# Graph layers in fp32 halves: turning the next unit's rows after value product 8 instead of 6

**Profiler page.** How to read it: one execution, slowest core, us unless ns; L and a number is a source line. 1 busy time by engine, 2 the same in 40 slices (tenths; PEclk the granted TensorE clock), 3 DMA queues, 4 the chain that set the end, 5 groups by cost and what they waited for, 6 DMA issues and landing times.

```text
span 1872.6 us, 30639 instructions
## 1 busy us (share of the span) xinstructions
PE 1732.7 (93%) x9856; PEld 1639.1 (88%) x9856; DVE 1254.2 (67%) x2738; ACT 886.8 (47%) x1783; POOL 817.1 (44%) x848
## 2 busy tenths in 40 slices
PE   7999999999999999995999898999998989989894
PEld 6988888888989888885989898989898989989894
DVE  4586776868585876866567566566575666665656
ACT  4536454554546454554443535444445344343442
POOL 5242432334242432325455356364553564545624
PEclk9999999999999999997999999999999999999997
DMA  6004020301202020302200202002002020020100
GB/s 210 7 23 143 27 85 6 106 6 37 75 22 84 28 84 6 107 16 75 71 1 20 87 0 88 18 20 87 0 30 77 19 87 0 20 87 0 71 1 34
DMA packets 76373, 91.98 MB, mean 49 GB/s; under 512 B 29616, under 2 KB 67504, under 8 KB 76336
## 3 DMA queue, kind: packets, MB, share of 16 engines
q1 hardware_dynamic: 76336, 91.51, 14.8%
HBM read 53.75 MB, written 25.17 MB: 42 GB/s over the span
## 4 chain that ended last, share of the span: by engine, by line
PE 32%; DVE 10%; ACT 6%; issue 5%; DVEq 0%; POOL 0%; ACTq 0%; POOLq 0%
PE s_work L1092 23%; PE s_work L1104 4%; PE b_turn L1053 3%; DVE b_z L1433 2%; DVE b_z L1390 2%; ACT b_z L1191 2%; DVE s_prob_lo L1373 2%; DVE s_fstats L1439 1%; ACT b_z L1199 1%; PE b_score_ps L101 1%; DVE b_turn L1368 1%; ACT s_v_hi L1185 1%; ACT s_expo L1173 1%; DVE s_own L1378 1%; DVE s_v_own L1356 0%
## 5 line engine op out<-in xcount | busy, mean ns | idle before, releaser
L1092 PE MATMUL s_work<-b_w_hi,b_ht 128*128 128x384 f32 x2304 | 637.4, 351 | 0.0
L1092 PEld LDWEIGHTS s_work<-b_w_hi,b_ht 128*128 128x128 f32 x2304 | 440.9, 198 | 0.0
L1092 PE MATMUL s_work<-b_w_lo,b_ht 128*128 128x384 f32 x1152 | 399.5, 347 | 0.0
L359 PE MATMUL g_work<-b_ht,b_w_hi 128*128 128x512 f32 x1152 | 357.5, 391 | 9.8 <-DVE b_w_lo L678 9.8
L1260 POOL TENSOR_TENSOR s_v_lo<-s_v_full,s_v_hi 128x384 fp32r<-128x384 f32 x256 | 242.3, 959 | 266.3 <-ACT s_v_hi L1185 265.8
L612 POOL TENSOR_TENSOR g_qv_lo<-g_v_full,g_qv_hi 128x384 fp32r<-128x384 f32 x128 | 132.7, 1055 | 376.9 <-ACT g_qv_hi L496 376.9
L1356 DVE TENSOR_TENSOR s_v_full<-s_work,b_bias 128x384 f32<-128x384 f32 x256 | 141.1, 556 | 180.2 <-PE s_work L1092 180.2
L359 PEld LDWEIGHTS g_work<-b_ht,b_w_hi 128*128 128x128 f32 x1152 | 215.9, 188 | 52.0 <-issue 9.8
L1092 PEld LDWEIGHTS s_work<-b_w_lo,b_ht 128*128 128x128 f32 x1152 | 228.4, 198 | 0.0
L359 PE MATMUL g_work<-b_ht,b_w_lo 128*128 128x512 f32 x576 | 225.8, 392 | 0.0
L701 DVE TENSOR_TENSOR g_qv_lo<-g_work,g_qv_hi 128x512 fp32r<-128x512 f32 x192 | 128.8, 688 | 117.4 <-ACT g_qv_hi L484 115.6
(11 more groups left out here) (142 smaller groups left out, 3201.9 us busy)
## 6 DMA issues: line engine op xcount, KB each, us to landing
b_x_in<-in_x_t SPq DMA_DIRECT2D x16, 768.0 KB, 7.0
g_x_res<-in_x SPq DMA_DIRECT2D x16, 768.0 KB, 7.6
b_x_in<-x SPq DMA_DIRECT2D x16, 768.0 KB, 5.1
s_x_res<-b_x_in SPq DMA_DIRECT2D x16, 768.0 KB, 5.8
x<-b_z SPq DMA_DIRECT2D x15, 768.0 KB, 3.8
out<-b_z SPq DMA_DIRECT2D x15, 768.0 KB, 3.6
b_a_tr<-in_adj_t SPq DMA_DIRECT2D x64, 64.0 KB, 3.4
g_a_nat<-in_adj SPq DMA_DIRECT2D x32, 64.0 KB, 2.4
```

The source lines that it names most:

```text
L359: mm = pe.matmul(bank[:], w, h, start=(n == 0), stop=(n == len(pairs) - 1))
L1092: mm = pe.matmul(bank[:, 0:H], h, w, start=(n == 0), stop=(n == len(pairs) - 1))
```

**Timings so far.**

- median of 3 runs: 1877.37 us (1875.14 to 1880.11)
- profiled execution: its own time: 1874.41 us
- profiled execution: span: 1872.6 us
- PE busy: 1732.7 us (93%)
- DVE busy: 1254.2 us (67%)
- ACT busy: 886.8 us (47%)
- POOL busy: 817.1 us (44%)
- mean granted TensorE clock: 0.965

**Computes.**

```python
def layer(h, params):
    wl, b_l, ws, b_s, wr, b_r, g, beta = params
    u = jnp.einsum('bid,bjd->bij', h, h) / temper
    a = jax.nn.softmax(u, axis=-1)
    delta = a * adjacency_matrix
    attn = delta / (jnp.sum(delta, axis=-1, keepdims=True) + 1e-10)
    hl = h @ wl.T + b_l
    hs = h @ ws.T + b_s
    hr = h @ wr.T + b_r
    diag_a = jnp.diagonal(attn, axis1=1, axis2=2)
    ctx = jnp.einsum('bij,bjd->bid', attn * upper, hl) + diag_a[..., None] * hs \
        + jnp.einsum('bij,bjd->bid', attn * lower, hr)
    mean = ctx.mean(-1, keepdims=True)
    var = ctx.var(-1, keepdims=True)
    o = (ctx - mean) / jnp.sqrt(var + LN_EPS) * g + beta
    return (jax.nn.relu(o), None)
...
x = _layernorm(x + _L0_gnn_ref(...), axis=-1)
x = _layernorm(x + _L1_gnn_ref(...), axis=-1)
```

**Change tried.** In TensorE's order, blocks 0 and 1 are turned after value 8 (before: after value 6) and block 2 after value 9 (before: after value 8). ScalarE reads blocks 0, 1 and 2 in a row, after the high halves of value tile 2. VectorE writes the low halves of blocks 0 and 1 after adding the bias to values 7 and 8.

```diff
@@ one_pass of TensorE
                     if layer_of(unit) == 1:
                         turn_exponentials(i, unit)
-                    for j in range(4, 7):
+                    for j in range(4, 9):
                         values(i, unit, j)
                     if more:
                         turn_block(i, unit + 1, 0)
                         turn_block(i, unit + 1, 1)
-                    values(i, unit, 7)
-                    values(i, unit, 8)
+                    values(i, unit, 9)
                     if more:
                         turn_block(i, unit + 1, 2)
-                    for j in range(9, VB):
+                    for j in range(10, VB):
                         values(i, unit, j)
@@ second_half of ScalarE
                 probabilities_hi(i, unit)
-                if more:
-                    turn_out(i, unit + 1, 0)
-                    turn_out(i, unit + 1, 1)
                 values_hi(i, unit, 2)
                 if more:
-                    turn_out(i, unit + 1, 2)
+                    for k in range(KO):
+                        turn_out(i, unit + 1, k)
                 values_hi(i, unit, 3)
@@ up_to_contexts of VectorE
                 probabilities_lo(i, unit)
+                biased_value(i, unit, 7)
+                biased_value(i, unit, 8)
                 if more:
                     turn_lo(i, unit + 1, 0)
-                biased_value(i, unit, 7)
-                if more:
                     turn_lo(i, unit + 1, 1)
-                biased_value(i, unit, 8)
                 biased_value(i, unit, 9)
```

**Predicted.** TensorE was taken to set the pace in the softmax phase. An upper bound of 122 us (73 us of wait, 49 us of clock) less 17 us coming back gave 105 us saved: likeliest 1773 us, range 1755 to 1812.

**Outcome.** Run time went down by 5.7%.

The changed kernel takes 1771.26 us (median, 1771.03 to 1771.62) against 1877.3 us: 106.0 us less, a ratio of 0.9434 with a 95% interval of 0.9418 to 0.9451. The profiled execution has a span of 1769.8 us against 1872.6 us, 102.8 us less, and a mean granted clock of 0.988 against 0.965. The two savings differ because the profiled execution of the kernel before was one of its shorter ones (1874.41 us).

What follows compares the result with a forecast made beforehand.

Steps and rivals of the forecast that it cites:

- The wait goes: TensorE's wait before turning the next unit's rows, 73.2 us in 31 units: nearly all of it was expected to go.
- The clock comes back: In the softmax phase TensorE's clock should stay up without the idle stretch: 31 times 1.6 us, 49 us saved.
- The third block waits for the first one's low half: Second layer: third block, reusing first one's bank, loses 0.2 to 0.5 us in half of the units, some 5 us.
- Less slack on VectorE: On VectorE in the softmax phase: an allowance of another 12 us coming back.
- Two products are just enough for the scores: Scores have two products (3.1 us) ahead of them instead of three, just enough for the third block's reads.
- The strongest way to the other side: Third block or scores wait over 2 us every unit, clock falls there, contexts delayed: about 1890 us; chance of slower 0.02.
- the clock's term: The part of the forecast saving from TensorE's clock staying up in the softmax phase: 49 us.
- the cost that comes back: Losses set against the saving, at the third block and through less slack on VectorE: 17 us.

**Why the prediction was right, and which of its terms were off.**

The main cause of the 106 us is one: TensorE no longer waits for the low probabilities before it turns the next unit's rows, because two value products of 1.56 us now stand ahead of the turning. It acts in two ways. The wait itself, 73.2 us in 31 units, is gone, and small new waits stand against it, 3.9 us at the third turned block and 8.7 us within the contexts. And TensorE's granted clock, which had fallen to 1.2 GHz in 24 stretches around the end of such waits, stays at 2.4 GHz. That is worth some 38 us: filling the wait of the kernel before with matmuls that nobody needs, its order untouched, made it 35.5 us faster (1840.98 us against 1876.47 us), with 4.3 us of new waits already taken off. With real work in that place the rest, some 70 us, follows.

Point by point:

- **The wait goes.** The prediction set 3.12 us of work against waits of 2.36 us, at most 3.1 us, and gave the full 73.2 us. The wait is no longer in the list; in the unit looked at, the low probabilities are ready 1.07 us before TensorE asks for them. Right, and right for the reason given: with TensorE's order changed alone, and both readers left as they were, the kernel took 1771.35 us, the same as with the whole change.
- **The clock comes back.** The prediction took 1.6 us of lost clock for each of 31 units, 49 us. The mechanism was right, the size too high: the records show 24 stretches at 1.2 GHz, not 31, and the matmuls in them lost 38.4 us. That is 1.6 us for each low stretch, the size predicted for each wait, so the step that failed is the count: the loss measured over 1100 to 1860 us, where 24 waits had 22 low stretches, was scaled to all 31 waits, but the first seven had only two. Two waits of 2.03 us show it in the kernel before: 921 to 927 us, with one of them, has a granted clock of 1.00, while 1347.5 to 1351.5 us, right behind the other, has 0.58.

```profile
921.00:927.00 6.00, 3.97 (x27) 3.77 (x26) 3.62 (x7) 4.16 (x7) 0.76 (x1) 1.00 0.00 0
945.00:1040.00 95.00, 87.13 (x523) 85.71 (x521) 63.45 (x146) 44.38 (x101) 54.50 (x56) 0.98 0.08 27
1347.50:1351.50 4.00, 3.90 (x17) 3.93 (x18) 0.69 (x1) 1.60 (x3) 3.84 (x5) 0.58 0.00 0
1040.00:1850.00 810.00, 747.78 (x4337) 738.53 (x4337) 509.70 (x1163) 360.62 (x810) 414.01 (x419) 0.95 0.11 38
```

  The second and fourth of these windows are long stretches of the phase, at 0.98 and 0.95. Counting waits gave more than there was; the windows should have been read over the whole phase. The Trainium skill, TensorE: Matmul & The Clock Gate, section "HAM oscillation — how this bites in real kernels", prices such a loss as the throttled time multiplied by (1 - 1.2/2.4), and describes a kernel that starts tile after tile at the low clock behind recurring waits. The trace agrees with the second, at 24 of 31 waits; the price would be 42.7 us by it, an estimate, where the matmuls lost 38.4 us.
- **The third block waits for the first one's low half.** 0.2 to 0.5 us in half of the units, some 5 us, was forecast; measured were 3.9 us in 16 units, 0.24 us each.
- **"Less slack on VectorE", 12 us.** This was an allowance without a row behind it, and too large. What came was 8.7 us in 7 units (5.6 us by the list of waits), and not at VectorE: the contexts wait for GpSimd's low halves of the values.
- **Two products are just enough for the scores.** Right, and close: in the first unit that turns rows of layer 1 the third block's low half is ready 0.78 us before the scores. With the turning one product later still, 10.5 us of waits at the scores and more elsewhere appeared, and the kernel took 1796.03 us. With it one product earlier the old wait was back at 0.83 us per unit, and the kernel took 1797.61 us. Of the three places tried the chosen one is the best, by 25 us to either side.
- **The strongest way to the other side**, waits over 2 us in every unit at the new place, did not come: the longest new wait in the list is 0.8 us.

The likeliest time, 1773 us, was 1.7 us off, which flatters the sum: the clock's term was some 10 us too high (49 us against 38.4 us in the low stretches), and the cost that comes back 4.4 us too high (17 us against 3.9 + 8.7 = 12.6 us). The two errors cancel in part, and that is luck.

**What to carry to other kernels.**

When the busiest engine waits at one fixed place in each round for a chain on other engines, look at what that chain starts from: if it starts ahead of work that needs none of it, move that work in front of the wait, as much as the longest wait asks for (here 2 products of 1.56 us against 3.1 us) and no more, as the next consumer sets the other edge. Recurring idle stretches on TensorE of 2 to 3 us cost about half as much again as they lasted here, by the clock (38.4 us on top of 73.2 us); read the granted clock in narrow windows behind the wait, and count the low stretches over the whole phase before scaling one. A short run that fills the wait with useless matmuls tells the clock's part apart from the idle time, once waits that are new in it are taken off.

**What the runs showed of the hardware.**

- Adding work can make a kernel faster: 341 matmuls of 128x384 in TensorE's idle time took 1876.47 us down to 1840.98 us, and the granted clock of 900 to 1750 us from 0.95 to 1.00.
- The clock did not fall at every idle stretch. Waits of 2.03 us left it at 1.00 at 921 us and took it to 0.58, over 4 us, at 1347.5 us. Of 31 waits, all 14 of 2.56 to 3.05 us had a low stretch at their end, and 10 of the 17 of 1.94 to 2.04 us. The low stretches began between 0.7 us before the wait ended and 1.4 us behind it; 23 of them lasted 3.41 us and one 6.83 us. Recurring waits of 0.83 us on average, at most 1.6 us, left the clock at 1.00 throughout. The runs do not show what makes the difference between two waits of equal length.
- The low clock made value products 1.85 times as long, not twice: three matmuls of 128x384 took 0.96 us at 1.2 GHz and 0.52 us at 2.4 GHz.
